# New slots for every task of a chunk in a two-direction Mamba layer with experts, router masking in seven vector instructions, the next chunk's first x and convolution before the chunk's end

## The chip, the cores and the metric

The kernel runs on one core of a Trainium2 chip. Its time is device microseconds of that core for the whole program, from inputs in HBM to the output in HBM. Three runs of the kernel before gave 4744.63, 4747.02 and 4750.57 us; their median, 4747.02 us, is the time before.

## The reference, cut to what matters

Four sequences of 2048 tokens with 256 features go through a selective scan forward and one backward, a projection and a layer norm, then through a layer of eight experts, of which each token takes two, and a shared one, and a second layer norm.

```python
def selective_scan(xc, dt, Bm, Cm, A, Dp):
    def step(h, ins):
        x_t, dt_t, B_t, C_t = ins
        dA = jnp.exp(dt_t[..., None] * A)
        h = dA * h + (dt_t * x_t)[..., None] * B_t[:, None, :]
        return (h, jnp.einsum('bdn,bn->bd', h, C_t))
...
    xi, z = jnp.split(x @ in_W.T, 2, axis=-1)
    xc = silu(causal_conv4(xi) + conv_b)                      # 512 channels
    x_dbl = xc @ xproj_W.T
    dt = softplus(x_dbl[..., :16] @ dt_W.T + dt_b)
    y = (selective_scan(xc, dt, Bm, Cm, A, Dp)) * silu(z)     # 16 states per channel
...
x = layernorm(x + concat(y_fwd, y_bwd) @ proj_W.T + proj_b)
activation = sqrt(softplus(x @ routing_W.T + expert_bias))
combine = the activation of the two largest of 8, else 0
x = layernorm(x + shared(x) + sum_e combine[e] * (silu(x @ rW1[e] + rb1[e]) @ rW2[e] + rb2[e]))
```

Everything is float32.

## The kernel before, in words

**Windows and steps.** The work is cut into 16 chunks of 512 tokens (four sequences of four) and each chunk into two windows, one for each direction `d`. A window scans 512 channels x 16 states x 512 tokens. A tile holds 128 of the 8192 (channel, state) pairs, so a window has `STEPS` = 64 steps, and four steps are a group with one row of B and one of C for each state. A step is

- ScalarE (`window` in `block.scalar`, L622): `da = exp(dt * A)` from `dt_s`, a copy of dt spread over partitions,
- `u = dtx_s * B`: for steps 0 and 1 of a group on VectorE (`times_b`, L878, with B in PSUM), for steps 2 and 3 together on GpSimd (`times_b`, L741),
- VectorE (`scan`, L897): `h = da * h + u` along the 512 tokens, into a ring `h` of 8 tiles. One of the two inputs is always in PSUM: `u_vec` for the first two steps, `da_pool` for the others.
- GpSimd (`times_c`, L752): for each group `p = h * C`, 128 x 2048 elements,
- TensorE: `b_to_psum` (L1081) copies the B row of the next group to PSUM, and `add_up` (L1093, with the skip term in L1090 at each fourth group) adds `p` over the states into `y`. `add_up` for group g comes at step 4(g+2).

VectorE may start group g when `times_c` of group g-2 is done (the ring). ScalarE has three buffers for VectorE's exponentials and two for GpSimd's steps, so it is at most 6 and 4 steps ahead of the scan. GpSimd's `times_b` for group g+2 stands behind its `times_c` of group g.

**The front of the next window.** While a window scans, the other direction's window is prepared (`front`). All of it goes through one PSUM bank, `fb`: TensorE writes it, ScalarE (or VectorE) empties it, and only then may TensorE write it again (`free_fb`). The tasks are, in this order: `x0` to `x3` (projection, TensorE L993) emptied by `X0` to `X3` (L547), each followed by `c0` to `c3` (four taps of the convolution, L984) emptied by `V0` to `V3` (L550); `z0` to `z3` emptied by `Z`; `SX` (Silu of xc, L524); `xp` (L977) emptied by `XP`; `dt0` to `dt3` (L970) emptied by `D`; `SP` (Softplus of dt, L532); `w0` to `w3` (xc to PSUM, L973), which VectorE multiplies into dt as `dx0` to `dx3` (L803); `SZ` (Silu of z, L528). GpSimd's `hs`, `hl` carry three columns between chunks for the convolution. `gate` (L811) multiplies y by silu(z), and `project` (L1008) with `stage_out` (L562) makes four blocks of the output of a window.

**Experts.** Windows of the second to fourth sequence (24 of 32) also run the experts for 256 tokens of the sequence before: sum of both directions, layer norm (`a1`, `a2`, `g1` to `k1` on GpSimd, `b0` to `v1` on VectorE, `n0`, `n1` on ScalarE), transposes `tr`, router `lg`, rank of each expert (`q1` to `q7`), `sp` and `p1` (square root of softplus), `up0` to `up4` emptied by `h0` to `h8`, `SH` (Silu, L594), `ct` and `cb0` to `cb3` (weights to all partitions), `m0` to `m3` (hid times weight, L862), `dn0` to `dn4` (L1071), `s2` (L866), and the second norm (`b2` to `v3`, `g2` to `k2`, `n2`, `n3`). The last eight units (the fourth sequence) run in a tail after the windows.

**What sets the order.** No scheduler: `PE_SLOTS`, `ACT_SLOTS`, `DVE_SLOTS`, `POOL_SLOTS` and the `MOE_` tables say after which of the 64 steps an engine issues a task, and each engine runs its own program in order with waits on semaphores. A slot is a place in an engine's queue, not a time. The DMAs are all issued by SP, in the order of its `window`; `keep_dt` and `keep_dtx` store dt and dt*x to HBM, and `load_spread` loads them back spread over partitions.

## Time and profile before

| | us |
|---|---|
| median of three runs | 4747.02 |
| profiled execution, its own time | 4752.86 |
| its span | 4751.1 |
| TensorE busy | 3928.7 (83%) |
| VectorE busy | 3683.2 (78%) |
| ScalarE busy | 2505.5 (53%) |
| GpSimd busy | 3809.4 (80%) |
| mean granted TensorE clock | 0.885 |

In the profile PE is TensorE's matmuls, PEld its weight loads, DVE VectorE, ACT ScalarE, POOL GpSimd, SPq the queue of SP. "Idle before" is time in which the engine had nothing running, and the arrow names what ended it. A float32 matmul is recorded as two passes. A line number is a line of the kernel before.

### The profile page before, as it was taken

To read this page: it belongs to the slowest core of one execution; us is meant where nothing else is said; L and a number is where in the kernel's file an instruction comes from. 1 tells how busy PE (TensorE), PEld (TensorE's weight loads), DVE (VectorE), ACT (ScalarE), POOL (GpSimd) and SP (SyncE) were. 2 spreads that over 40 slices of the span, in tenths; PEclk is the share of its full clock that TensorE was granted. 3 is DMA by queue.
4 is the path that set the end of the run, shared out by engine and by line. 5 is a ranking of instruction groups with operands and counts; after the bars stand their busy time and mean duration, and the time that the engine had idled before them with its cause. 6 is when DMAs were issued, how large, how long until landed. Compare 5 with 4: busy or idle time off the path is not lost.

```text
span 4751.1 us, 42186 instructions
## 1 busy us (share of the span) xinstructions
PE 3928.7 (83%) x12818; PEld 1702.1 (36%) x12818; DVE 3683.2 (78%) x4072; ACT 2505.5 (53%) x4085; POOL 3809.4 (80%) x1677
## 2 busy tenths in 40 slices
PE   6788888877888888888888888888888888887787
PEld 2222222222333333333333333333333333333466
DVE  1788888888888888788888888888888888889611
ACT  2555555555555555555555555555555556554422
POOL 1788888888988888898888898888889888889721
PEclk8888888888898899898899989889998889998777
DMA  3233333234433332334343343333334334324300
GB/s 138 111 131 131 117 130 125 105 115 150 153 142 138 141 140 106 146 143 158 122 156 128 114 153 142 139 140 140 117 143 146 147 128 151 138 102 153 108 0 18
DMA packets 169433, 606.46 MB, mean 128 GB/s; under 512 B 16731, under 2 KB 66917, under 8 KB 121590
## 3 DMA queue, kind: packets, MB, share of 16 engines
q1 hardware_dynamic: 169206, 603.77, 34.7%
q8 instruction: 101, 1.65, 0.1%
q14 instruction: 126, 1.03, 0.1%
HBM read 508.81 MB, written 94.90 MB: 127 GB/s over the span
## 4 chain that ended last, share of the span: by engine, by line
PE 38%; DVE 20%; POOL 19%; issue 12%; ACT 10%; DMA 1%; DVEq 0%; SPq 0%; POOLq 0%; ACTq 0%
POOL p L752 10%; DVE h L897 10%; PE fb L984 6%; PE fb L993 6%; PE mb L1071 5%; POOL u_pool L741 5%; DVE u_vec L878 4%; PE y L1093 4%; PE mb L1008 3%; PE fb L977 3%; PE b_ps L1081 2%; ACT da_pool L622 2%; DVE small L856 1%; ACT xc L524 1%; DVE small L848 1%
## 5 line engine op out<-in xcount | busy, mean ns | idle before, releaser
L752 POOL TENSOR_TENSOR p<-h,c_rows 128x2048 f32<-128x2048 f32 x512 | 2315.3, 4522 | 569.8 <-DVE h L897 569.5
L897 DVE TENSOR_TENSOR_SCAN h<-da_vec,state,u_vec 128x512 f32<-128x512 f32 x1024 | 1310.5, 1280 | 417.5 <-ACT da_vec L622 305.7
L897 DVE TENSOR_TENSOR_SCAN h<-da_pool,state,u_pool 128x512 f32<-128x512 f32 x1024 | 1265.5, 1266 | 200.0 <-ACT da_pool L622 193.0
L741 POOL TENSOR_TENSOR u_pool<-spread,b_rows 128x1024 f32<-128x1024 f32 x512 | 1209.3, 2362 | 47.9 <-DMA spread<-dtx_d 47.9
L622 ACT ACTIVATE da_pool<-spread,a_neg 128x512 f32<-128x512 f32 x1024 | 698.9, 683 | 738.0 <-DVE h L897 737.2
L1081 PE MATMUL b_ps<-b_rows,ident 128*128 128x512 f32 x1024 | 635.7, 707 | 188.4 <-DVE u_vec L878 187.2
L622 ACT ACTIVATE da_vec<-spread,a_neg 128x512 f32<-128x512 f32 x1024 | 722.2, 717 | 86.7 <-DVE h L897 86.3
L1093 PE MATMUL y<-p,fold 128*32 128x512 f32 x4112 | 648.6, 709 | 138.0 <-POOL p L752 137.9
L878 DVE TENSOR_TENSOR u_vec<-b_ps,spread 128x512 f32<-128x512 f32 x1024 | 704.8, 688 | 17.0 <-PE b_ps L1081 1.8
L993 PE MATMUL fb<-x_t,fw 128*128 128x512 f32 x1024 | 516.8, 628 | 60.4 <-ACT zs L554 30.4
L984 PE MATMUL fb<-xi,fw 128*128 128x512 f32 x1024 | 471.1, 602 | 93.3 <-ACT xi L547 69.7
L1081 PEld LDWEIGHTS b_ps<-b_rows,ident 128*128 128x128 f32 x1024 | 195.0, 210 | 477.0 <-DVE u_vec L878 305.0
L984 PEld LDWEIGHTS fb<-xi,fw 128*128 128x128 f32 x1024 | 188.5, 191 | 346.8 <-issue 218.2
L993 PEld LDWEIGHTS fb<-x_t,fw 128*128 128x128 f32 x1024 | 186.6, 196 | 344.3 <-issue 234.1
L1093 PEld LDWEIGHTS y<-p,fold 128*32 128x32 f32 x4112 | 87.0, 116 | 608.0 <-issue 312.1
L1008 PE MATMUL mb<-out_w,zs 128*128 128x256 f32 x1056 | 261.6, 391 | 2.3 <-ACT stage L562 1.4
L1071 PE MATMUL mb<-wbuf,hid 128*128 128x256 f32 x864 | 243.7, 440 | 0.0
L1008 PEld LDWEIGHTS mb<-out_w,zs 128*128 128x128 f32 x1056 | 193.5, 191 | 89.7 <-issue 66.0
L1041 PE MATMUL mb<-large,wbuf 128*128 128x256 f32 x864 | 216.3, 391 | 6.5 <-DVE small L831 6.5
L973 PE MATMUL fb<-xc,ident 128*128 128x512 f32 x256 | 166.3, 735 | 65.1 <-DVE dt L803 64.4
L1055 PE MATMUL mb<-thin,ident 9*128 9x256 f32 x384 | 154.3, 537 | 69.0 <-DVE hid L862 69.0
L1071 PEld LDWEIGHTS mb<-wbuf,hid 128*128 128x128 f32 x864 | 185.7, 223 | 66.8 <-issue 37.7
(266 smaller groups left out, 3632.7 us busy)
## 6 DMA issues: line engine op xcount, KB each, us to landing
spread<-dt_d SPq DMA_DIRECT2D x128, 1024.0 KB, 6.2
spread<-dtx_d SPq DMA_DIRECT2D x128, 1024.0 KB, 8.3
fw<-in_fw SPq DMA_DIRECT2D x33, 2048.0 KB, 10.3
wbuf<-in_w SPq DMA_DIRECT2D x49, 1152.0 KB, 7.4
b_rows<-bc SPq DMA_DIRECT2D x32, 1024.0 KB, 5.0
dt_d<-dt SPq DMA_DIRECT2D x32, 1024.0 KB, 5.1
dtx_d<-dt SPq DMA_DIRECT2D x128, 256.0 KB, 2.0
c_rows<-bc SPq DMA_DIRECT2D x128, 256.0 KB, 3.7
```

The lines of the kernel that those rows point to most:

```text
L622: nc.scalar.activation(out, dt_s[:, i % 2, s % 4, :], ACT.Exp, scale=a_neg[:, win.d, s:s + 1]).then_inc(s_exp, 1)
L741: nc.gpsimd.tensor_tensor(u_pool[:, at:at + 2, :], dtx_s[:, i % 2, 2:4, :], b_rows[:, e, q:q + 1, :].broadcast_to([P, 2, T]), ALU.mult).th ...
L752: nc.gpsimd.tensor_tensor(p[:, to:to + 4, :], h[:, at:at + 4, :], c_rows[:, q:q + 1, :].broadcast_to([P, 4, T]), ALU.mult).then_inc(s_mul, 1)
L878: nc.vector.tensor_tensor(u_vec[:, :], b_ps[s // 4 % 2][:, :], dtx_s[:, i % 2, s % 4, :], ALU.mult).then_inc(s_u_vec, 1)
L897: nc.vector.tensor_tensor_scan(h[:, s % RING, :], da, u, state[:, win.d, s:s + 1], ALU.mult, ALU.add).then_inc(s_scan, 1)
L984: mm = nc.tensor.matmul(fb[:, :], conv_d[:, i, k, :], xi[:, i % 2, k:k + T], start=(k == 0), stop=(k == TAPS - 1))
L993: mm = nc.tensor.matmul(fb[:, :], in_w[:, k, col:col + P], x_t[:, k, :], start=(k == 0), stop=(k == 1))
L1008: mm = nc.tensor.matmul(mb[:, 0:DM], zs[:, pd, k, t * P:(t + 1) * P], out_w[:, pd, k, :], start=(k == 0 and pd == 1), stop=(k == NT - 1))
L1041: mm = nc.tensor.matmul(ex.mb[:, (e % 2) * UNIT:(e % 2 + 1) * UNIT], w1[:, k, e, :], ex.x1_t[:, k, :], start=(k == 0), stop=(k == 1))
L1071: mm = nc.tensor.matmul(out, ex.hid[:, e - 1, t * P:(t + 1) * P], w2[:, e - 1, :], start=False, stop=(e == EALL))
L1081: nc.tensor.matmul(b_ps[g % 2][:, :], ident[:, :], b_rows[:, e, g % 4, :], start=True, stop=True).then_inc(s_b_ps, 1)
L1093: mm = nc.tensor.matmul(y[SUB * c:SUB * (c + 1), :], fold[:, :], p[:, 4 * (g % P_GROUPS) + c, :], start=False, stop=(q == 3))
```

## The change

All slots get new numbers. In the pairs of matmul and copy, `x` is 6 slots before its copy (was 3), `c` 7 (was 3), `z` 5 or 6 (was 2 or 3), `dt` 5 (was 3). `x0` and `c0` stand at slots -5 and -2, which is steps 59 and 62 of the window before (`following`). `SH` and `SZ`, both at step 46 before, are at 45 and 53. The seven `q` operations become eight: comparisons for each half, written as scalar_tensor_tensor with a factor 1.0, the sum over the row as before, and `q8`, which does on VectorE what `q7` and GpSimd's `p2` did (select rank below 1.5 and multiply by the root). `g2` to `k2` and `n2`, `n3` move into the next window. On SP the stores and loads of the front get another order. The copies of B to PSUM stay on TensorE.

```diff
 PE_SLOTS = table(
-    (0, "x0"), (3, "c0"), (5, "x1"), (7, "c1"), (9, "x2"), (11, "c2"), (13, "x3"), (15, "c3"), (17, "z0"), (18, "z1"),
-    (20, "xp"), (24, "dt0"), (25, "dt1"), (28, "dt2"), (29, "dt3"), (32, "z2"), (33, "z3"),
+    (-5, "x0"), (-2, "c0"), (1, "x1"), (3, "c1"), (6, "x2"), (9, "c2"), (12, "x3"), (15, "c3"), (19, "z0"),
+    (22, "xp"), (26, "dt0"), (28, "dt1"), (30, "dt2"), (32, "dt3"), (34, "z1"), (37, "w0"), (40, "z2"), (42, "w1"),
...
 ACT_SLOTS = table(
-    (3, "X0"), (6, "V0"), (8, "X1"), (10, "V1"), (12, "X2"), (14, "V2"), (16, "X3"), (18, "V3"), (19, "Z0"), (20, "Z1"),
-    (20, "SX"), (24, "XP"), (27, "D0"), (28, "D1"), (31, "D2"), (32, "D3"), (33, "SP"), (34, "Z2"), (36, "Z3"),
-    (46, "SZ"))
-DVE_SLOTS = table((37, "dx0"), (41, "dx1"), (43, "dx2"), (45, "dx3"))
+    (1, "X0"), (5, "V0"), (7, "X1"), (10, "V1"), (12, "X2"), (16, "V2"), (18, "X3"), (22, "V3"), (22, "SX"),
+    (25, "Z0"), (28, "XP"), (31, "D0"), (33, "D1"), (35, "D2"), (37, "D3"), (38, "SP"), (40, "Z1"), (45, "Z2"),
+    (50, "Z3"), (53, "SZ"))
+DVE_SLOTS = table((39, "dx0"), (44, "dx1"), (49, "dx2"), (52, "dx3"))
...
                 load_spread(win, 1, 0)
                 gone, next_one = neighbour(win, -1), neighbour(win, 1)
+                part_store(win, 0)
                 if gone:
                     unit_store(gone)
-                for t in range(4):
-                    part_store(win, t)
+                part_store(win, 1)
+                part_store(win, 2)
                 load_spread(win, 2, 0)
+                part_store(win, 3)
                 if not win.last:
                     put_rows(win)
                     load_b(win)
-                    keep_dt(win)
                 load_spread(win, 3, 0)
                 if not win.last:
-                    load_front(win)
-                    keep_dtx(win, 0)
+                    keep_dt(win)
                 if experts:
                     load_w2(win)
                 if not win.last:
-                    for i in range(1, NT):
-                        keep_dtx(win, i)
+                    keep_dtx(win, 0)
+                    keep_dtx(win, 1)
                     load_spread(win, 0, 1)
+                    load_front(win)
+                    keep_dtx(win, 2)
+                    keep_dtx(win, 3)
                     for q in range(2):
                         load_c(win, q)
...
-                    if name in ("q1", "q2"):
-                        op = nc.vector.tensor_tensor(out[:, :, :, :], other, own, cmp)
...
-                            op = nc.vector.tensor_tensor(ge, ge, before[:, :], ALU.mult)
...
-                            op = nc.vector.tensor_scalar(ex.chosen[:, :, :], ex.rank[:, :, :], 1.5, None, ALU.is_lt)
+                    if int(k) <= 4:
+                        op = stt(out[:, t, :, :], other, 1.0, own, ALU.mult, cmp)
...
+                        if name == "q5":
+                            op = stt(same, same, 1.0, before[:, :], ALU.mult, ALU.mult)
+                        elif name == "q6":
+                            op = stt(gt, gt, 1.0, same, ALU.mult, ALU.add)
...
+                            op = stt(ex.comb[:, :, 0:NEXP], ex.rank[:, :, :], 1.5,
+                                     ex.root[:, :].rearrange("p (t e) -> p t e", t=2), ALU.is_lt, ALU.mult)
...
+                    if after:
+                        for name in PE_SLOTS.get(s - STEPS, ()):
+                            front(after, name)
```

ScalarE around the Silu of xc (L524 before, L535 after), steps 18 to 22. `zs<-fb` are the copies Z0 and Z1, `xc<-fb` is V3, `large<-mb` is xt. Before:

```order
L550 ACTIVATE xc<-fb,conv_b 128x512
L569 ACTIVATE state<-h,carry 128x4
L622 ACTIVATE da_pool<-spread,a_neg 128x512
L554 COPY zs<-fb 128x512
L622 ACTIVATE da_vec<-spread,a_neg 128x512
L554 COPY zs<-fb 128x512
L524 ACT_TABLE_LOAD
L524 ACTIVATE xc<-xc 128x2048
L585 COPY large<-mb 128x512
L622 ACT_TABLE_LOAD
L622 ACTIVATE da_vec<-spread,a_neg 128x512
```

With the change, steps 22 to 25:

```order
L561 ACTIVATE xc<-fb,conv_b 128x512
L535 ACT_TABLE_LOAD
L535 ACTIVATE xc<-xc 128x2048
L580 ACTIVATE state<-h,carry 128x4
L633 ACT_TABLE_LOAD
L633 ACTIVATE da_pool<-spread,a_neg 128x512
L573 COPY stage<-mb 128x256
L633 ACTIVATE da_vec<-spread,a_neg 128x512
L596 COPY large<-mb 128x512
L633 ACTIVATE da_vec<-spread,a_neg 128x512
L565 COPY zs<-fb 128x512
```

The Silu stands right behind V3, without a z copy in front of it, and xt is outside the two table loads.

VectorE in the router, from `lg` (`small<-mb,router_b`) on. `h<-` is a scan, which this listing names like the new router instructions. Before:

```order
L831 TENSOR_TENSOR small<-mb,router_b 128x16
L897 SCALAR_TENSOR_TENSOR h<-da_pool,state,u_pool 128x512
L842 TENSOR_TENSOR small<-small 128x128 x2
L897 SCALAR_TENSOR_TENSOR h<-da_pool,state,u_pool 128x512
L846 TENSOR_TENSOR small<-small 128x128
L878 TENSOR_TENSOR u_vec<-b_ps,spread 128x512
L897 SCALAR_TENSOR_TENSOR h<-da_vec,state,u_vec 128x512
L848 TENSOR_TENSOR small<-small,before 128x128
```

With the change:

```order
L843 TENSOR_TENSOR small<-mb,router_b 128x16
L908 SCALAR_TENSOR_TENSOR h<-da_pool,state,u_pool 128x512
L855 SCALAR_TENSOR_TENSOR small<-small 128x64 x2
L889 TENSOR_TENSOR u_vec<-b_ps,spread 128x512
L908 SCALAR_TENSOR_TENSOR h<-da_vec,state,u_vec 128x512
L855 SCALAR_TENSOR_TENSOR small<-small 128x64 x2
L889 TENSOR_TENSOR u_vec<-b_ps,spread 128x512
L908 SCALAR_TENSOR_TENSOR h<-da_vec,state,u_vec 128x512
L859 SCALAR_TENSOR_TENSOR small<-small,before 128x128
L908 SCALAR_TENSOR_TENSOR h<-da_pool,state,u_pool 128x512
L861 SCALAR_TENSOR_TENSOR small<-small 128x128
```

Two comparisons of 128 elements are four of 64, and all six stand closer together.

TensorE at the end of a window, from the last but one B copy on (`b_ps<-b_rows`); `fb<-x_t` is an x, `fb<-xi` a convolution, `mb<-wbuf` the down projection. Before, x0 and c0 come with the new window:

```order
L1081 MATMUL b_ps<-b_rows,ident 128x512
L1093 MATMUL y<-p,fold 32x512 x4
L1081 MATMUL b_ps<-b_rows,ident 128x512
L1093 MATMUL y<-p,fold 32x512 x4
L993 MATMUL fb<-x_t,fw 128x512 x2
L984 MATMUL fb<-xi,fw 128x512 x4
L1081 MATMUL b_ps<-b_rows,ident 128x512
```

With the change:

```order
L1082 MATMUL mb<-wbuf,hid 128x256 x8
L1004 MATMUL fb<-x_t,fw 128x512 x2
L1092 MATMUL b_ps<-b_rows,ident 128x512
L1104 MATMUL y<-p,fold 32x512 x4
L995 MATMUL fb<-xi,fw 128x512 x4
L1092 MATMUL b_ps<-b_rows,ident 128x512
L1104 MATMUL y<-p,fold 32x512 x4
L1004 MATMUL fb<-x_t,fw 128x512 x2
```

x0 is in front of the last B copy of the window, and c0 behind it.

## Rows read from the trace of the kernel before

**Rows 1.** The page: busy time, share and instructions of each engine.

```profile
PE 3928.7 (83%) x12818; PEld 1702.1 (36%) x12818; DVE 3683.2 (78%) x4072; ACT 2505.5 (53%) x4085; POOL 3809.4 (80%) x1677
```

**Rows 2.** Timeline, VectorE: L903 opens each window (start us, us, ...).

```profile
238.22 0.13 DVE L903 COPY carry<-carry_tab 128x1 f32<-128x1 f32 x1
...
1122.51 0.13 DVE L903 COPY carry<-carry_tab 128x1 f32<-128x1 f32 x1
...
4340.89 0.13 DVE L903 COPY carry<-carry_tab 128x1 f32<-128x1 f32 x1
```

**Rows 3.** Stages: length, busy PE, PEld, DVE, ACT, POOL, clock, DMA share, GB/s.

```profile
744.00:871.00 127.00, 102.14 (x300) 33.89 (x296) 104.51 (x107) 69.53 (x111) 110.40 (x41) 0.86 0.34 125
2522.00:2662.00 140.00, 116.85 (x395) 51.17 (x394) 115.89 (x128) 77.92 (x128) 119.33 (x53) 0.91 0.37 137
```

**Rows 4.** Groups of GpSimd's instructions, 2521.8 to 2661.6 us: busy, mean | idle before.

```profile
L752 POOL TENSOR_TENSOR p<-h,c_rows 128x2048 f32<-128x2048 f32 x16 | 72.4, 4524 | 18.2 <-DVE h L897 18.2
...
L719 POOL TENSOR_SCALAR small<-small 128x2 f32<-128x2 f32 x2 | 0.4, 222 | 1.8 <-DVE small L828 1.7
```

**Rows 5.** Timeline, GpSimd, the same window: start us, us, ..., [idle before].

```profile
2579.93 4.53 POOL L752 TENSOR_TENSOR p<-h,c_rows 128x2048 f32<-128x2048 f32 x1 [10.36 <-DVE h L897]
...
2589.60 4.51 POOL L752 TENSOR_TENSOR p<-h,c_rows 128x2048 f32<-128x2048 f32 x1 [2.79 <-DVE h L897]
...
2598.56 4.53 POOL L752 TENSOR_TENSOR p<-h,c_rows 128x2048 f32<-128x2048 f32 x1 [2.13 <-DVE h L897]
...
2605.36 2.94 POOL L722 TENSOR_TENSOR small<-small,half 128x16 f32<-128x16 f32 x1
...
2608.62 4.53 POOL L752 TENSOR_TENSOR p<-h,c_rows 128x2048 f32<-128x2048 f32 x1
...
2615.42 4.52 POOL L752 TENSOR_TENSOR p<-h,c_rows 128x2048 f32<-128x2048 f32 x1
```

**Rows 6.** Timeline, VectorE, the same window.

```profile
2522.69 1.28 DVE L897 TENSOR_TENSOR_SCAN h<-da_vec,state,u_vec 128x512 f32<-128x512 f32 x1
...
2529.16 1.28 DVE L897 TENSOR_TENSOR_SCAN h<-da_vec,state,u_vec 128x512 f32<-128x512 f32 x1
...
2573.04 1.28 DVE L897 TENSOR_TENSOR_SCAN h<-da_vec,state,u_vec 128x512 f32<-128x512 f32 x1 [5.75 <-ACT da_vec L622]
...
2581.97 2.63 DVE L848 TENSOR_TENSOR small<-small,before 128x128 f32<-128x128 f32 x1
...
2655.68 0.69 DVE L866 TENSOR_TENSOR large<-large,mb 128x512 f32<-128x512 f32 x1 [3.29 <-PE mb L1071]
```

**Rows 7.** Timeline, ScalarE, the same window, steps 19 and 20.

```profile
2564.03 0.58 ACT L554 COPY zs<-fb 128x512 f32<-128x512 f32 x1 [2.70 <-PE fb L993]
...
2567.30 1.28 ACT L524 ACT_TABLE_LOAD   x1
2568.59 1.91 ACT L524 ACTIVATE xc<-xc 128x2048 f32<-128x2048 f32 x1
...
2570.99 1.28 ACT L622 ACT_TABLE_LOAD   x1
```

**Rows 8.** Instructions of L848 and L856 in windows and tail: duration ns min/median/max, first and last start.

```profile
L848 DVE TENSOR_TENSOR small<-small,before x24: 2627/2635/2645, 1182.1 to 4389.6; 128x128 f32<-128x128 f32 x24
L848 DVE TENSOR_TENSOR u_pool<-u_pool,before x8: 291/292/294, 4499.1 to 4633.4; 128x128 f32<-128x128 f32 x8
...
L856 DVE TENSOR_SCALAR small<-small x24: 2699/2703/2708, 1191.6 to 4399.1; 128x16 f32<-128x16 f32 x24
L856 DVE TENSOR_SCALAR u_pool<-u_pool x8: 174/174/176, 4500.0 to 4634.4; 128x16 f32<-128x16 f32 x8
```

**Rows 9.** DMAs to landing: the store of dt (L369), then the load of fw (L395).

```profile
DMA to landing us min/median/max: 4.3/5.1/5.4
...
DMA to landing us min/median/max: 8.3/10.3/13.6
```

**Rows 10.** Stage with its granted clock (columns as in rows 3).

```profile
2628.00:2638.00 10.00, 7.41 (x18) 3.03 (x18) 9.60 (x11) 4.89 (x9) 10.00 (x4) 0.50 0.53 212
```

More of the change, by code:

```diff
@@ L262, in neighbour, with following @@
             if not 2 * NCH <= k < 2 * NCHUNK:
+                return None
+            return Window(k // 2, k % 2, k // 2 // NCH, k // 2 % NCH)
+        def following(win):
+            k = 2 * win.j + win.d + 1
+            if k >= 2 * NCHUNK - 1:
                 return None
@@ L764, in window @@
                             front(win, name)
+                    if gone:
+                        for name in MOE_POOL.get(STEPS + s, ()):
+                            expert(gone, name)
                     if experts:
@@ L786, in rest_of_it @@
             def rest_of_it():
+                for name in ("g2", "e2", "r2", "k2"):
+                    expert(neighbour(Window(NCHUNK, 0), -1), name)
                 pool.wait_ge(s_scan, Window(NCHUNK, 0).at(s_scan, STEPS, -1))
@@ L833, in expert @@
                 elif kind == "q":
-                    other = ex.logit[:, :, :].unsqueeze(2).broadcast_to([P, 2, NEXP, NEXP])
-                    own = ex.logit[:, :, :].unsqueeze(3).broadcast_to([P, 2, NEXP, NEXP])
                     f = "p t e o -> p (t e o)"
-                    gt, ge = ex.cmp_gt[:, :, :, :].rearrange(f), ex.cmp_ge[:, :, :, :].rearrange(f)
-                    if name in ("q1", "q2"):
+                    gt, same = ex.cmp_gt[:, :, :, :].rearrange(f), ex.cmp_eq[:, :, :, :].rearrange(f)
@@ L840, in expert @@
+                    stt = nc.vector.scalar_tensor_tensor
+                    if int(k) <= 4:
                         dve.wait_ge(ex.m_dve, win.unit(ex.m_dve, MDVE_AT["lg"]))
-                        out, cmp = (ex.cmp_gt, ALU.is_gt) if name == "q1" else (ex.cmp_ge, ALU.is_ge)
-                        op = nc.vector.tensor_tensor(out[:, :, :, :], other, own, cmp)
+                        t = (int(k) - 1) // 2
+                        other = ex.logit[:, t, :].unsqueeze(1).broadcast_to([P, NEXP, NEXP])
+                        own = ex.logit[:, t, :].unsqueeze(2).broadcast_to([P, NEXP, NEXP])
+                        out, cmp = (ex.cmp_gt, ALU.is_gt) if k in "13" else (ex.cmp_eq, ALU.is_equal)
+                        op = stt(out[:, t, :, :], other, 1.0, own, ALU.mult, cmp)
@@ L1097, in window @@
             def window(win, experts):
+                after = following(win)
                 for s in range(STEPS):
@@ L1124, in _ @@
             w0 = Window(None, 1)
-            for s in range(STEPS):
-                for name in PE_SLOTS.get(s, ()):
+            for s in sorted(PE_SLOTS):
+                for name in PE_SLOTS[s]:
                     front(w0, name)
@@ L1142, in _ @@
             pe.wait_ge(s_set_dve, 7)
+            for s in range(-STEPS, 0):
+                for name in PE_SLOTS.get(s, ()):
+                    front(Window(0, 0, 0, 0), name)
             b_to_psum(w0, 0, 1)
```

53 lines of the change are left out of this document (23 added, 30 removed), and 1 row of the table PE_SLOTS.

## Prediction

> **What bounds the kernel now.** I read the page first, then one window of each kind on each engine. The page [rows 1] shows three engines busy for 78% to 83% of the span, so no engine is the bound by itself, and the question is who waits for whom. The starts of the windows [rows 2] cut the span into stages: a first window of 137.9 us, seven windows without expert work at (1122.5 - 238.2) / 7 = 126.3 us each, 23 windows with expert work at (4340.9 - 1122.5) / 23 = 139.9 us each, a last window, and a tail. What the change is worth is decided in the 23.
>
> In such a window GpSimd is busy for 119.3 us of 140 [rows 3]. Its steady rate, when it waits for nothing, is one group of four steps (times_c, then times_b) every 2615.42 - 2608.62 = 6.80 us [rows 5]; 16 groups are 108.8 us, and the rest is small work. VectorE, when it waits for nothing, does a group in 2529.16 - 2522.69 = 6.47 us [rows 6]. So both would run at nearly the same pace, GpSimd a little slower, and a window of about 119.7 us is GpSimd's floor. It takes 139.9 because GpSimd stands idle 18.2 us before times_c and 1.7 before g2, 19.9 together, always for VectorE [rows 4]: 10.36, 2.79 and 2.13 us of it lie in steps 20 to 32 [rows 5], 1.7 before g2, and 2.9 in three pieces, near steps 16 and 53 and at the window's end.
>
> Who holds up VectorE there? **The 10.36 us**: ScalarE waits 2.70 us for the z0 matmul, copies, waits again for z1, loads the Silu table (1.28), runs Silu (1.91), copies x1 transposed, and loads the Exp table again (1.28) [rows 7]; no exponential comes between 2565.2 and 2572.3, and VectorE waits 5.75 us for one [rows 6]. Before that it had already lost four waits of 1.0 to 2.4 us behind ScalarE, which sat in its fixed order waiting for a convolution or a projection. **The 2.79 and 2.13 us**: two tiny router instructions on VectorE, the product with `before` (L848) and the comparison with 1.5 (L856), take 2.64 and 2.70 us in all 24 windows, but 0.29 and 0.17 us in the tail [rows 8]. The first ends at 2584.60 [rows 6], when GpSimd's times_c of 2579.93 + 4.53 ends, so it waits for the running GpSimd instruction. **The 1.7 us**: VectorE waits 3.29 us for the last down projection before it adds it (L866) [rows 6], and GpSimd's g2 stands in its queue behind that.
>
> **The change, part by part.**
>
> *ScalarE slots.* A copy follows its matmul now by 5 to 7 slots, where it was 2 to 4. ScalarE runs ahead of VectorE: an exponential waits for the scan that frees its buffer, 6 steps back or 4. So its slot s comes near VectorE's step s-5, and old offsets of 2 to 4 made ScalarE wait for TensorE, while the new ones land after the matmul. The Silu block loses both z copies: from the free buffer of step 22 it is exp 0.69, V3 0.69, 1.28, 1.91, 1.28, exp 0.68, 6.5 us with a little overlap, against about 7 us that VectorE needs for the steps between. Of the 10.36 us I leave 0.7, for the lg matmul: `tr` waits for the fourth staging copy at slot 23, behind the Silu, and VectorE's `lg` at 22 then waits about 2 us, as it does now, mostly out of its lead. That lead is at most 6.80 + 2.36 - 6.47 = 2.7 us (GpSimd's group and one times_b, less VectorE's group), and it regrows by only 0.33 us a group.
>
> *Silu of hid and of z apart.* They shared one table load at step 46; now they stand at 45 and 53. That is one Silu and one Exp load more in each of 23 windows, 2 x 1.28 = 2.6 us [rows 7]. ScalarE is busy for 77.9 us of 140 [rows 3]; a block of load, Silu, load is 4.5 us, less than the 5 or more steps that the buffers hold. I cost it at nothing; without that cover it would be 2.6 us a window.
>
> *Router on VectorE.* The old six operations from L842 to L850 and L856 hold 0.28 x 2 + 0.27 + 2.64 + 0.45 + 2.70 us. The new ones are seven scalar_tensor_tensor instructions, all with both inputs in SBUF, and GpSimd loses p2 (0.2 us). The trace has no such instruction on these tiles. Low end: as in the tail, 0.17 to 0.29 us each, 1.7 us together, so VectorE gains 4.9 and both idles of GpSimd (4.9 us) go. High end: each waits for the running GpSimd instruction, up to 4.52 us. I take the low end, narrowly, because the scan (L897), also an instruction with tensor, scalar and tensor, takes 1.28 us whether GpSimd is busy or not [rows 6]; but it always has one input in PSUM, so both ends stay in. The Trainium skill, "SBUF — State Buffer", section "Who interferes with whom", speaks against it: a VectorE instruction with two SBUF inputs contends with a GpSimd instruction that reads SBUF, whatever its form. By that, the time would be that of rival A.
>
> *Steps 36 to 53.* Here VectorE has dx0 to dx3, m0 to m3, two gates and the new q8, about 0.6 us each over the scans: 5.9 us in five groups. It regains 5 x 0.33, and p1 (2.94 us on GpSimd [rows 5]) gives it its lead back just before. Added is a wait: dt is stored after the third spread load on SP, and its Softplus moved from slot 33 to 38, while dx0, which overwrites dt, moved only from 37 to 39. From the free buffer of step 38, Softplus is done after about 3.9 us and VectorE reaches dx0 after about 8.2; the store lands in 5.1 us [rows 9] and 0.4 to issue, so VectorE waits at least 1.2 us. In the old order it had 11.5 us for that. Together GpSimd idles 3 us here (now about 1).
>
> *Window's end.* g2, e2, r2, k2 move to step 3 of the next window, n2 and n3 to step 13, so the 1.7 us and the piece behind it (0.7) go. m3 to s2 is 8 slots instead of 7, which takes 1.7 of the 3.29 us. VectorE's s2 and statistics still cost more than it has: I leave 1.8.
>
> *x0 and c0 early, on TensorE.* They stand before the window's end, after dn4. The queue behind x0 is the B copy of step 64, with four steps in hand. x_t and fw are now loaded behind the first spread load, all after step 48; fw lands in 8.3 to 13.6 us [rows 9] and x0 comes about 16 us later. TensorE is busy for 116.9 us at 0.91 of full clock [rows 3], about 107 us at full clock, so it fits into 127, but the groups with steps 8 to 15 hold about 9 us each against 6.8. For that and for stretches at half clock (the granted clock was 0.50, the 1.2 GHz level, in a stretch where TensorE had waited for GpSimd's and VectorE's products [rows 10]) I add 2 us.
>
> **Sum.** An expert window: 119.7 + 0.7 + 3 + 1.8 + 2 = 127.2, say 127. A window without experts: GpSimd is busy for 110.4 us of 127 [rows 3]; with the dt store, no p1 to give the lead back, and c0 in a stretch of slow clock, I add 5.6: 116. The first window has 138 - 12. The last one, without the next front, loses the router waits: -5. Prologue and tail: nothing (x0 and c0 come before the first B copy now, some us later; the tail's router had no waits). So -12 - 7 x 10.3 - 23 x 12.9 - 5 = -386 us. The profiled execution took 4752.9 us with a span of 4751.1; the median of the three runs is 4747.0, 0.1% less. Forecast: **4747 - 387 = 4360 us**.
>
> **Rivals.**
>
> *A: the new router instructions wait for GpSimd* (0.30). For: [rows 8], since every router operation that met a busy GpSimd waited. Against: the three at L842 and L846 were short, but GpSimd was idle just then. In the new order q1 finds a busy GpSimd: q1 waits out its lead, q2 the next times_c (4.5 us), q3 the next times_b, and then GpSimd has run dry and idles while VectorE does steps 24 to 27, 5.2 us. q8 adds little. So 132.7 a window: 4360 + 23 x 5.5 + 5 = 4491 us.
>
> *B: the chain through the one bank fb is late* (0.20). x0, X0, c0, V0, x1 and so on to w3 are 42 hops in order. If TensorE's 9 us groups or the early loads put each window back by what four ScalarE waits cost now (about 6 us), expert windows take 133 and the others 121: 4360 + 23 x 6 + 7 x 5 = 4533 us. For: ScalarE waited for the convolution again and again, and TensorE's load is unchanged. Against: the offsets grew by 3 slots everywhere.
>
> *C, the other side: slower* (0.05). The same wait as A without running dry: seven instructions each held for a whole times_c, 7 x 4.52 = 31.6 us on a VectorE that needs about 115 us (115.9 busy [rows 3], less 4.9, and some 4 of short gaps between instructions): 147 a window, 4747 + 24 x 7 = 4915 us. It decides from a mean wait of (140 - 115) / 7 = 3.6 us. Against: GpSimd needs VectorE's scans and can't stay busy meanwhile.
>
> *D: the bound was elsewhere and nothing moves* (0.01). 4747 us. GpSimd's idle time is named, so I hardly believe it.
>
> **How the numbers follow.** The forecast has 0.44: 4360 us, by itself 4290 to 4430 (expert windows of 124 to 130). With A and B the range is 4280 to 4550; outside lie C, D and the edges. A measurement of this kernel tells 0.2% (9 us) from nothing. Faster by more than that: the forecast, A, B and most edges, 0.93; within it 0.02; slower 0.05.
>
> **What the new profile would show.** Right: windows 127 us apart; GpSimd's idle time in a window under 8 us; no wait of VectorE for an exponential over 2 us near step 22; the new router instructions near 0.2 us each; VectorE's dt product waiting for the dt_d store; a wait before s2 under 2 us; 46 more table loads on ScalarE. Wrong: a router instruction of 2 to 4.5 us (A); ScalarE still waiting for TensorE's fb, or TensorE waiting for fw at x0 (B).

## The result, and the profile after

The changed kernel takes **4714.5 us** (median of 4 runs, 4709.8 to 4721.3) where the kernel before takes 4746.6 on the same chip: ratio **0.9932**, 95% interval 0.9915 to 0.995. It is faster, but by 32 us and not by 387; 4360 was forecast, and 4714.5 lies outside the range. The profiled execution has a span of 4707.9 us.

The page of the changed kernel, sections 1 and 5, answers to [rows 1] and [rows 4]:

```profile
PE 3918.6 (83%) x12818; PEld 1737.4 (37%) x12818; DVE 3690.4 (78%) x4104; ACT 2561.2 (54%) x4131; POOL 3806.4 (81%) x1645
...
L758 POOL TENSOR_TENSOR p<-h,c_rows 128x2048 f32<-128x2048 f32 x512 | 2318.0, 4527 | 404.5 <-DVE h L908 344.3
...
L823 DVE TENSOR_TENSOR zs<-y,zs 128x512 f32<-128x512 f32 x129 | 88.1, 683 | 222.4 <-PE y L1104 222.3
```

The busy times hardly moved. What moved is the list of waits. The next lines are the waits of VectorE (DVE) and of GpSimd (POOL) in the whole changed program: engine, line waiting, what for, us in total, times, longest. The same view of the kernel before follows, with the rows of the same lines.

```profile
DVE zs L823 <- PE y L1104: 222.3, 86, 6.6
DVE u_vec L889 <- PE b_ps L1092: 123.9, 52, 16.9
...
POOL p L758 <- DVE h L908: 344.3, 141, 35.2
POOL small L733 <- ACT small L601: 158.2, 24, 9.1
```

```profile
DVE h L897 <- ACT da_vec L622: 305.7, 101, 6.6
DVE h L897 <- ACT da_pool L622: 193.5, 122, 3.4
...
DVE zs L811 <- PE y L1093: 10.4, 2, 6.6
...
POOL p L752 <- DVE h L897: 569.5, 204, 10.4
```

VectorE had waited 499.2 us for exponentials; in the changed kernel it is 34.9 us for GpSimd's exponentials (`da_pool`), in 24 pieces of at most 1.5, and 1.4 for its own (`da_vec`). That is as forecast, and yet the program is only 32 us shorter. In the place of those waits stand a wait of VectorE for TensorE in `gate` (L823) and one of GpSimd for ScalarE in `p1` (L733).

By the starts of the windows (VectorE's carry copies; windows 0, 1, 8 and 31 start at 103.26, 239.25, 1085.72 and 4281.49 us) the stages came out as follows, against [rows 2]:

| | before | forecast | after |
|---|---|---|---|
| first window | 137.9 | 126 | 136.0 |
| each of 7 windows without experts | 126.3 | 116 | 120.9 |
| each of 23 windows with experts | 139.9 | 127 | 138.95 |
| start of window 31 to the end of the span | 410.2 | 405 | 426.4 |

The profile's columns of one window of each kind (columns as in [rows 3]):

```profile
720.90:844.70 123.80, 99.28 (x297) 35.42 (x296) 104.50 (x108) 69.21 (x110) 110.77 (x41) 0.89 0.34 128
2615.81:2755.60 139.79, 121.06 (x403) 52.70 (x402) 116.12 (x130) 80.19 (x129) 119.03 (x51) 0.91 0.37 136
```

**Three places in the second of these windows.** The gate at VectorE's step 5, and TensorE's queue in front of it (timeline: start, duration, instruction, idle before):

```profile
2629.56 0.69 DVE L823 TENSOR_TENSOR zs<-y,zs 128x512 f32<-128x512 f32 x1 [3.00 <-PE y L1104]
```

```profile
2623.97 3.67 PE L995 MATMUL fb<-xi,fw 128*128 128x512 f32 x8 [0.99 <-ACT xi L558]
2627.48 1.02 PE L1092 MATMUL b_ps<-b_rows,ident 128*128 128x512 f32 x2
2628.43 1.06 PE L1104 MATMUL y<-p,fold 128*32 128x512 f32 x8
```

VectorE's gate needs the last `add_up` of the other direction, which stands at TensorE's slot 4. In front of it, at slot 3, is now c1 (L995, 3.67 us), which itself waited 0.99 us for ScalarE's copy of x1 out of `fb`. The wait is there in every window: the first gate waited 3.0 us on average in both kinds, the second (step 21) 2.6, the third (step 37) 1.85 in windows with experts and nothing in the others, the fourth nothing.

The router at VectorE's steps 23 and 24, and GpSimd beside it:

```profile
2669.26 0.33 DVE L855 SCALAR_TENSOR_TENSOR small<-small 128x64 f32<-128x64 f32 x2
...
2671.54 4.84 DVE L855 SCALAR_TENSOR_TENSOR small<-small 128x64 f32<-128x64 f32 x2
```

```profile
2669.43 4.55 POOL L758 TENSOR_TENSOR p<-h,c_rows 128x2048 f32<-128x2048 f32 x1 [2.73 <-DVE h L908]
2673.94 2.35 POOL L747 TENSOR_TENSOR u_pool<-spread,b_rows 128x1024 f32<-128x1024 f32 x1
...
2681.20 4.52 POOL L758 TENSOR_TENSOR p<-h,c_rows 128x2048 f32<-128x2048 f32 x1 [4.78 <-DVE h L908]
```

q1 and q2 were issued before GpSimd's times_c began at 2669.43 and took 0.33 us together. q3, issued under a running times_c, took 2.53 us, until that ended at 2673.98; q4, issued under the `times_b` of 2673.94, took the rest, until that was over too at 2676.29. Then GpSimd had nothing to do and idled 4.78 us. It is the same in 23 of the 24 expert windows: q3 takes 2.2 to 2.5 us and ends with the times_c, q4 takes 2.4 and ends with the `times_b`. Over the whole program the comparisons in the windows and those in the tail (minimum, median, maximum in ns):

```profile
L855 DVE SCALAR_TENSOR_TENSOR small<-small x96: 199/1260/4551, 1136.2 to 4335.0; 128x64 f32<-128x64 f32 x96
L855 DVE SCALAR_TENSOR_TENSOR u_pool<-u_pool x32: 215/219/223, 4441.5 to 4581.8; 128x64 f32<-128x64 f32 x32
```

And p1, with ScalarE's work in front of the `sp` (L601) that it needs:

```profile
2696.29 0.84 ACT L612 ACTIVATE hid<-mb,b 128x256 f32<-128x256 f32 x2 [1.34 <-PE mb L1052]
...
2697.73 1.28 ACT L543 ACT_TABLE_LOAD   x1
2699.02 1.91 ACT L543 ACTIVATE dt<-dt 128x2048 f32<-128x2048 f32 x1
2700.84 0.20 ACT L601 ACTIVATE small<-small 128x16 f32<-128x16 f32 x1
```

```profile
2701.12 2.93 POOL L733 TENSOR_TENSOR small<-small,half 128x16 f32<-128x16 f32 x1 [6.28 <-ACT small L601]
```

### The profile page after: what moved, and what is told of

Its sections match the earlier page's. It is cut to its first block, busy times and chain, and to the rows that moved or that the text cites. A ratio compares the mean times of both kernels' runs of the same rounds, so it can differ in the third digit from the quotient of the medians.

```text
span 4707.9 us, 42209 instructions
## 1 busy us (share of the span) xinstructions
PE 3918.6 (83%) x12818; PEld 1737.4 (37%) x12818; DVE 3690.4 (78%) x4104; ACT 2561.2 (54%) x4131; POOL 3806.4 (81%) x1645
## 4 chain that ended last, share of the span: by engine, by line
PE 42%; DVE 24%; issue 18%; POOL 10%; ACT 4%; DMA 1%; DVEq 1%; SPq 0%; POOLq 0%; ACTq 0%
DVE h L908 13%; PE fb L995 8%; POOL p L758 7%; DVE u_vec L889 6%; PE y L1104 5%; PE mb L1019 5%; PE fb L1004 5%; PE b_ps L1092 5%; PE mb L1082 4%; DVE small L855 3%; POOL u_pool L747 2%; ACT da_pool L633 1%; PE fb L984 1%; PE mb L1066 1%; PE y L1101 1%
## 5 line engine op out<-in xcount | busy, mean ns | idle before, releaser
L758 POOL TENSOR_TENSOR p<-h,c_rows 128x2048 f32<-128x2048 f32 x512 | 2318.0, 4527 | 404.5 <-DVE h L908 344.3
L889 DVE TENSOR_TENSOR u_vec<-b_ps,spread 128x512 f32<-128x512 f32 x1024 | 707.3, 691 | 173.5 <-PE b_ps L1092 123.9
L1004 PE MATMUL fb<-x_t,fw 128*128 128x512 f32 x1024 | 597.3, 714 | 217.2 <-ACT xc L561 146.9
L1092 PE MATMUL b_ps<-b_rows,ident 128*128 128x512 f32 x1024 | 607.4, 678 | 28.2 <-DVE u_vec L889 28.2
L1104 PE MATMUL y<-p,fold 128*32 128x512 f32 x4112 | 597.4, 655 | 17.9 <-POOL p L758 17.9
L995 PE MATMUL fb<-xi,fw 128*128 128x512 f32 x1024 | 486.8, 619 | 88.9 <-ACT xi L558 88.9
L1004 PEld LDWEIGHTS fb<-x_t,fw 128*128 128x128 f32 x1024 | 202.2, 212 | 539.7 <-issue 244.0
L1052 PE MATMUL mb<-large,wbuf 128*128 128x256 f32 x864 | 264.0, 455 | 95.3 <-ACT hid L612 95.3
L995 PEld LDWEIGHTS fb<-xi,fw 128*128 128x128 f32 x1024 | 192.9, 196 | 383.6 <-issue 221.5
L1019 PE MATMUL mb<-out_w,zs 128*128 128x256 f32 x1056 | 276.2, 407 | 2.3 <-ACT stage L573 1.4
L1052 PEld LDWEIGHTS mb<-large,wbuf 128*128 128x128 f32 x864 | 185.0, 226 | 219.6 <-ACT hid L612 115.5
L823 DVE TENSOR_TENSOR zs<-y,zs 128x512 f32<-128x512 f32 x129 | 88.1, 683 | 222.4 <-PE y L1104 222.3
L580 ACT ACTIVATE state<-h,carry 128x4 f32<-128x4 f32 x512 | 150.6, 294 | 105.0 <-DVE h L908 104.9
```

What stands on the lines that cost most here:

```text
L758: nc.gpsimd.tensor_tensor(p[:, to:to + 4, :], h[:, at:at + 4, :], c_rows[:, q:q + 1, :].broadcast_to([P, 4, T]), ALU.mult).then_inc(s_mul, 1)
L889: nc.vector.tensor_tensor(u_vec[:, :], b_ps[s // 4 % 2][:, :], dtx_s[:, i % 2, s % 4, :], ALU.mult).then_inc(s_u_vec, 1)
L995: mm = nc.tensor.matmul(fb[:, :], conv_d[:, i, k, :], xi[:, i % 2, k:k + T], start=(k == 0), stop=(k == TAPS - 1))
L1004: mm = nc.tensor.matmul(fb[:, :], in_w[:, k, col:col + P], x_t[:, k, :], start=(k == 0), stop=(k == 1))
L1019: mm = nc.tensor.matmul(mb[:, 0:DM], zs[:, pd, k, t * P:(t + 1) * P], out_w[:, pd, k, :], start=(k == 0 and pd == 1), stop=(k == NT - 1))
L1052: mm = nc.tensor.matmul(ex.mb[:, (e % 2) * UNIT:(e % 2 + 1) * UNIT], w1[:, k, e, :], ex.x1_t[:, k, :], start=(k == 0), stop=(k == 1))
```

## The experiments

Every run below was timed in 3 rounds beside the kernel before. The numbers are its median, its ratio to the kernel before with the 95% interval in brackets, and the mean distance between starts of windows, without experts / with experts (changed kernel: 120.9 / 138.95). What a run gained or lost "against the changed kernel" is counted from 4714.5 us; the kernel before took 4746.6 to 4749.8 in every set of rounds. The diffs show only the entries and lines that matter, cut out of their tables.

**e1, the slots alone**: all new slots, but the router as in the kernel before, with p2 on GpSimd.

```diff
-op = stt(out[:, t, :, :], other, 1.0, own, ALU.mult, cmp)
+op = nc.vector.tensor_tensor(out[:, :, :, :], other, own, cmp)
```

> The changed kernel with the router operations of the kernel before (tensor_tensor, tensor_scalar, p2 on GpSimd), in the new slots. Theory 1 (two SBUF inputs wait for GpSimd in any form, so the new form of the router gives nothing back): within 0.5% of the changed kernel, 4700 to 4740 us, and here too one router operation of 2 to 4.5 us in each expert window. Rival (the new form costs more because it has more such instructions, and the slots alone are good): under 4650 us.

4770.0 us, 1.0047 [1.003, 1.0065]; 120.8 / 141.2. Both ideas missed the time: this is 55 us slower than the changed kernel. The windows without experts gain all that the change gains; those with experts lose. In each of the 24 expert windows the subtraction (`q3`, two SBUF inputs) took 4.47 to 4.50 us, a whole times_c, and the comparison with 1.5 took 2.70 again. So the old form waits in the new slots too, as the first idea said, and for longer.

**e2, the router alone**: the kernel before with the new comparisons and q8 in its own slots.

> The kernel before with the seven new router instructions near the old slots. Theory 1: they wait as the old ones did (one of them 2 to 4.5 us), so the time stays within 0.5% of before, 4725 to 4770 us. Rival (my prediction: scalar_tensor_tensor does not wait): each near 0.2 us, GpSimd's idle pieces of 2.79 and 2.13 us gone, 24 x 4.9 = 118 us less, 4630 us.

4761.1 us, 1.0031 [1.0021, 1.0042]; 126.3 / 140.3. This is as the first idea expected. q1 to q4 take 0.19 to 0.22 us each (94 of 96), because GpSimd sits idle for 10.64 us behind ScalarE's block just then, but the product with `before`, now `q5`, takes 2.60 and q8 2.98 us (medians), as in [rows 8]. So the new form by itself removes no wait; in the old order its comparisons merely fell into a pause of GpSimd.

**e3, comparisons with one input in SBUF**: in the changed kernel, q1 to q6 become sums over a row, in the same slots (q7 was one already), so the ranks, and with them the experts' weights, are not those of the reference.

```diff
-op = stt(out[:, t, :, :], other, 1.0, own, ALU.mult, cmp)
+op = nc.vector.tensor_reduce(out[:, t, :, 0], other, AX.X, ALU.add)
```

> The changed kernel with q1 to q7 as sums over the broadcast logits, one SBUF input each, about as many elements (so the weights of the experts are not the reference's). Theory 1: none of them waits, VectorE gets 4.5 us back in each of 24 windows and GpSimd's idle piece of 4.8 us shrinks; if nothing else is late there, 24 x 4.5 = 108 us less than the changed kernel, 4606 us. Rival (TensorE is late in the same steps and takes the place of the lock): less than 50 us less.

4616.1 us, 0.9728 [0.9714, 0.9743]; 121.4 / 134.8. With one input in SBUF 98 us came off the changed kernel, near the 108 expected. 48 of the 96 sums in place of q1 to q4 were issued under a running times_c, and none took more than 0.22 us. The gates still waited 248.0 us in all, p1 171.3.

**e4, p1 two steps later** (and q8, ct, cb0, m0 and SH behind it):

```diff
-(33, "p1"),   (40, "q8")
+(35, "p1"),   (42, "q8")
```

> The changed kernel with GpSimd's p1 two slots later (33 to 35, behind the next times_c and times_b), q8, ct, cb0, SH and m0 one or two slots later. Theory 2 (p1 stands in GpSimd's queue before ScalarE has done sp at slot 38, and holds up times_c): the idle piece of 6.3 to 9.1 us before p1 goes, 3 to 6 us a window, 70 to 150 us less than the changed kernel, 4565 to 4645 us. Rival (GpSimd would wait for VectorE there anyway): within 30 us of the changed kernel.

4731.7 us, 0.9967 [0.9954, 0.998]; 121.4 / 139.75. p1's own wait went from 158.2 to 18.9 us, and the time did not fall; it is 17 us longer, inside the rival's range: GpSimd waited for VectorE's scans 468.1 us instead of 344.3, and the gates 273.9 instead of 222.3. Removing this wait only moved the time to others.

**e5, the gates one VectorE step later**:

```diff
-GATE_SLOTS = {5: 3, 21: 0, 37: 1, 53: 2}
+GATE_SLOTS = {6: 3, 22: 0, 38: 1, 54: 2}
```

> The changed kernel with the four gates one step later on VectorE (6, 22, 38, 54). Theory 3 (TensorE, in its fixed order, comes late to add_up, and VectorE waits for it at the gates): the gate waits of 3.0, 2.9 and 1.5 to 3.3 us shrink by the step between, 1.2 to 2 us each, and the kernel gains 30 to 100 us on the changed one, 4615 to 4685 us. Rival (the wait only moves to the next B copy or to times_c): within 20 us of the changed kernel.

**4544.3 us**, 0.9574 [0.956, 0.9588]; 114.5 / 133.9. Four numbers of the table took off 170 us, where 30 to 100 was expected. TensorE does the same in its queue, but VectorE has one more scan to do before it needs y. Start of a window (VectorE, then TensorE): c1 waits even longer for ScalarE than in the changed kernel, and the gate waits less:

```profile
2385.05 0.69 DVE L823 TENSOR_TENSOR zs<-y,zs 128x512 f32<-128x512 f32 x1 [1.83 <-PE y L1104]
```

```profile
2379.45 3.67 PE L995 MATMUL fb<-xi,fw 128*128 128x512 f32 x8 [2.63 <-ACT xi L558]
2382.96 1.02 PE L1092 MATMUL b_ps<-b_rows,ident 128*128 128x512 f32 x2
2383.91 1.07 PE L1104 MATMUL y<-p,fold 128*32 128x512 f32 x8
```

Over the program the gates wait 103.4 us instead of 222.3. The waits for the B copy fell with them from 123.9 to 29.8, though nothing of b_to_psum was touched. Together they fell by 213 us, so the sum of such waits is not the time they cost. A window without experts became 6.4 us shorter though its gates wait only about 2.4 us less.

TensorE's clock is one thing that came with it. The granted clock 17.4 us after the start of the two windows shown, changed kernel and e5 (columns as in [rows 3]):

```profile
2633.20:2636.70 3.50, 3.50 (x5) 1.14 (x4) 3.23 (x5) 1.38 (x3) 3.50 (x1) 0.51 0.00 0
2388.80:2392.30 3.50, 3.50 (x15) 1.10 (x14) 3.36 (x5) 2.17 (x6) 3.50 (x1) 1.00 0.18 61
```

In the changed kernel TensorE had just waited 3.33 us for V1 before x2; the clock then stood at its 1.2 GHz level in this stretch, in all 23 windows with experts, and x2 took 3.45 us. In e5 it did not wait there, the clock stood at 2.4 GHz in all 23, and x2 took 1.98 us. No run tells which part of the 170 us is the clock's.

**e6, c1 behind the addition** (TensorE's slot 5 in place of 3):

```diff
-(3, "c1"), (6, "x2")
+(5, "c1"), (6, "x2")
```

> The changed kernel with one TensorE slot moved: c1 from 3 to 5, behind the B copy and add_up of step 4. Theory 3: the gate at step 5 waits for that add_up, which stands behind c1 and its wait for X1, so the gate's 3.0 us go in all windows; as much as 31 x 3 = 93 us less than the changed kernel, at least 30. Rival (what is won there is lost in the steps after, because the chain through fb is later): within 20 us.

4600.4 us, 0.9691 [0.9672, 0.971]; 117.4 / 135.3. The same place from the other side, and 114 us, more than the 93 expected: the gate waits fell to 113.3 us, and of this the first gate has nothing left (93.1 in the changed kernel). So c1 in front of add_up is shown as the cause at the first gate, which is worth two thirds of what e5 gives. Left are 53.0 us at step 21, 53.7 at step 37 and 6.6 in the tail. What holds up TensorE at these two steps was not moved by itself.

**e7, two of the four taps left out**: convolutions of half the length in every window, so the output is another one.

> The changed kernel with two of the four convolution taps left out (so the output is not the reference's): 1.7 us less of TensorE for each c, 6.9 us a window, all in steps 62 to 17. Theory 3 (TensorE's own work in these steps makes it late): the waits of VectorE for y and b_ps in steps 5 to 21 (9 us a window) fall by half or more, 100 us or more less than the changed kernel, 4610 us or less. Rival (TensorE is late because it waits for ScalarE in the chain, not because of its load): less than 50 us.

4621.0 us, 0.9737 [0.9721, 0.9754]; 117.0 / 136.9. Less work on TensorE helps too, by 93 us, though its mean granted clock was lower here, 0.881 against 0.895: its queue was late, not only its order unlucky. The waits fell by less than the half that was expected (gates 222.3 to 170.4, B copy 123.9 to 69.9), and the time lies between the two ideas. It gives less than moving the gates by one step.

**e8, one operand of each comparison in PSUM**: the bias is added by a third matmul, so the logits stay in PSUM, and the results of `same` go there too. `q1` to `q7` also stand one or two steps earlier than in the changed kernel, and the first up projection waits for `q7`. The output is the reference's.

```diff
-other = ex.logit[:, t, :].unsqueeze(1).broadcast_to([P, NEXP, NEXP])
+other = ex.mb[:, t * NEXP:(t + 1) * NEXP].unsqueeze(1).broadcast_to([P, NEXP, NEXP])
-out, cmp = (ex.cmp_gt, ALU.is_gt) if k in "13" else (ex.cmp_eq, ALU.is_equal)
+out, cmp = (ex.cmp_gt, ALU.is_gt) if k in "13" else (same4, ALU.is_equal)
```

> The changed kernel with the logits and one comparison in PSUM (the bias by a third matmul), so that q1 to q6 have one input in SBUF and one in PSUM, and up0 waits for q7. The weights stay right. Theory 1: no router instruction before q8 waits for GpSimd, and the time is that of the one-input kernel, 4616 us, within 20. Rival (any read of two operands waits, wherever they are): as the changed kernel, 4715 us.

4630.1 us, 0.9749 [0.9734, 0.9763]; 121.3 / 134.8. That is within the 20 us expected of e3. Windows with experts are as long as there (134.8 both); from the start of the last window to the end it takes 13 us more. The 84 us are not all due to the place of the operands: in their earlier slots only 4 of the 96 comparisons of the windows were issued under a running times_c or `times_b`, so these would mostly have been short with two SBUF inputs too, as in e2. The clean pair is the product with `before` (`q5`), the same instruction of the same size, issued under a times_c in all 24 windows of both kernels. In e2, with both inputs in SBUF, and here, with one in PSUM (the 25th is of the tail):

```profile
L843 DVE SCALAR_TENSOR_TENSOR small<-small,before x24: 2585/2599/2608, 1182.5 to 4398.9; 128x128 f32<-128x128 f32 x24
```

```profile
L859 DVE SCALAR_TENSOR_TENSOR mb<-mb,before x25: 273/275/299, 1142.1 to 4350.4; 128x128 f32<-128x128 f32 x25
```

For the comparisons themselves e13 below has the proof. There 81 of 96 were issued under a running times_c or `times_b`, 35 of them under a times_c, all with one input in PSUM:

```profile
L855 DVE SCALAR_TENSOR_TENSOR small<-mb,small x48: 215/220/226, 1076.9 to 4114.4; 128x64 f32<-128x64 f32 x48
L855 DVE SCALAR_TENSOR_TENSOR mb<-mb,small x48: 206/216/223, 1077.0 to 4116.6; 128x64 f32<-128x64 f32 x48
```

At most 226 ns where the form with two SBUF inputs took up to 4551. With e3 this shows that it is where the operands lie, not the number of instructions.

**e9, control: the kernel before with the late gates.**

> Control of e5: the kernel before, with the four gates one VectorE step later (6, 22, 38, 54) and nothing else. Theory: the late gates of e5 paid only because the new slots put c1, c3 and z0 in front of the additions that the gates wait for. In the kernel before, the gates waited for TensorE only 10.4 us in the whole program, so that is the most there is to win: ratio 0.997 to 1.003. Rival: a gate one step later is worth the same in any order of slots (the engines get more slack), then 50 to 170 us less, ratio 0.965 to 0.99.

4746.3 us, 1.0000 [0.999, 1.0009]. A late gate is worth nothing by itself; it is worth 170 us with the new slots. For the first gate e6 shows why: c1 now stands in front of its addition. The text of the expectation names c3 and z0 too, but c3 stands at slot 15 in both tables, and z0 was in front of the addition of slot 20 before as well (17, now 19). There VectorE's side has changed also: in windows with experts the gate of step 21 ran 52.5 to 53.9 us after the start of the window before, and in the changed kernel 46.9 to 49.9, its own wait included. Which of the two makes that gate wait was not separated.

**e10, late gates and the router of e8.**

> The changed kernel with the late gates of e5 and the router of e8 (logits and one comparison in PSUM). Theory: the two losses are independent, the gate waits sit at steps 5, 21 and 37 and the router's wait at step 23: the expert window falls from 133.9 (e5) by the 4.8 us wait at the router to about 129, times 24 windows, and the time to about 4430 to 4460 us, windows without experts stay at 114.5. Rival: the time that VectorE wins at the router is given back at the next wait (p1 on GpSimd waits for ScalarE's sp, 6.45 us in e5, and would wait 11), then about 4520 to 4545 us.

4511.9 us, 0.9502 [0.9483, 0.9521]; 114.4 / 132.0. A miss by 50 us: the two do not add. e5 took 5.0 us off an expert window, e8 4.1, both together 7.0, and on top of e5 the router is worth 32 us, not 84. The rival had one place right: GpSimd waited 9.1 us before p1 in the window below, where it had waited 6.5 in e5. In the program it is 184.0 instead of 157.8 us, so this place took back 26 us, about half of the miss.

```profile
POOL small L733 <- ACT small L601: 9.1, 1, 9.1
```

**e11, p1 later as well.**

> As e10, with p1 at GpSimd's step 35 in place of 33, and what follows it moved as in e4. Alone (e4) this gave nothing against the changed kernel, since the gates waited more in return. Theory: with the gates and the router out of the way p1's wait of 6.45 us (or the 11 us that e10 may leave) is the latest thing in the expert window: up to 6 us for each of 24 windows less than e10, 4320 to 4400 us. Rival: VectorE's own busy time (116 us of the window) with the waits around dx0, q8 and the masked weights bounds it: within 20 us of e10.

4520.0 us, 0.9525 [0.9511, 0.9539]; 114.5 / 132.15. p1's wait fell from 184.0 to 11.4 us in the program, GpSimd's wait for the scans rose from 149.0 to 303.2. The rival (within 20 us of e10) was right: it is 8 us longer.

**e12, c1 later as well**: the fastest kernel of the study.

> As e11, with the convolution of the second group behind the addition of the step on TensorE (c1 at step 5 in place of 3). In e6 this move alone took 114 us off, but by the gate wait, which the late gates have already taken. Theory: 0 to 40 us less than e11 (what is left of the 1.8 us wait of the first gate). Rival: the queue behind c1 matters for the B copies too, then 60 us or more.

**4492.5 us**, 0.9465 [0.9451, 0.9479]; 114.1 / 131.6. As expected, 28 us less than e11. The waits of VectorE and GpSimd in one of its expert windows, of 132.6 us:

```profile
DVE h L908 <- POOL p L758: 4.9, 3, 2.4
DVE h L908 <- ACT da_pool L633: 3.9, 2, 2.7
DVE small L843 <- PE mb L1040: 3.6, 1, 3.6
DVE dt L815 <- DMA dt_d<-dt: 1.8, 1, 1.8
```

```profile
POOL p L758 <- DVE h L908: 9.5, 7, 3.0
POOL p L758 <- PE y L1106: 2.2, 2, 1.4
```

**e13, the logits and comparisons one or two VectorE steps later, and e14, dx0 and dx1 later too** (41 and 45 in place of 39 and 44), on top of e12 and of e13.

```diff
-(22, "lg"), (22, "q1"), (22, "q2"), (23, "q3"), (23, "q4"), (24, "q5"), (24, "q6"), (25, "q7")
+(24, "lg"), (24, "q1"), (24, "q2"), (24, "q3"), (25, "q4"), (25, "q5"), (26, "q6"), (26, "q7")
```

The first two up projections come one step later as well (26 and 28).

> As e12, with the logits' copy and the comparisons two VectorE steps later (24 to 26 in place of 22 to 25) and the first two up projections one step later (26, 28). In e12 VectorE waits 3.6 us for the logits in each of 24 windows, and GpSimd is kept waiting behind it. Theory: the wait is a single one, its 2.5 to 3.6 us come off every expert window, 60 to 85 us less than e12, about 4410 to 4435 us. Rival: TensorE, GpSimd and ScalarE take the time up elsewhere (GpSimd needs 119 of the 131.6 us, TensorE 114 to 117), then less than 25 us.

4507.7 us, 0.9499 [0.9483, 0.9514]; 114.5 / 132.1. A miss: 60 to 85 us less than e12 was expected, and it is 15 us longer.

> As e13, with VectorE's products dx0 and dx1 later (41 and 45 in place of 39 and 44): dx0 waits 1.5 to 1.8 us for the stored dt in e12. Theory: another 1 to 1.8 us of every window, 30 to 55 us less than e13. Rival: the wait before it, 2.7 us for da_pool (ScalarE is at its Softplus and its two table loads), sets the place and dx0's wait was beside it: within 15 us of e13.

4499.2 us, 0.9471 [0.9457, 0.9485]; 113.3 / 132.1. This is the rival, within 15 us of e13. The wait of 3.6 us for the logits is gone, and so is, in e14, dx0's, and the expert window is no shorter. One window of e13 (132.94 us):

```profile
DVE h L908 <- POOL p L758: 5.2, 4, 2.5
DVE h L908 <- ACT da_pool L633: 5.2, 4, 2.7
DVE u_vec L889 <- PE b_ps L1094: 2.8, 2, 2.5
...
DVE small L843 <- PE mb L1040: 0.2, 1, 0.2
```

```profile
POOL p L758 <- DVE h L908: 8.3, 6, 3.0
POOL p L758 <- PE y L1106: 3.7, 2, 3.2
```

VectorE's waits are spread over GpSimd, ScalarE and TensorE, none over 2.7 us, and GpSimd waits for additions of TensorE, which is busy for 115.7 of 132.9 us. No wait that was taken away here accounts for the 5 us by which these windows exceed 127.

## Why the prediction was wrong, point by point

- **ScalarE's block: right.** VectorE's waits for exponentials fell from 499.2 to 36.3 us. **GpSimd's idle time: not as forecast.** Its wait for the scans fell from 569.5 to 344.3 us only, and in the window shown it stood idle for 139.79 - 119.03 = 20.8 us, where under 8 was forecast; the next points say for what.
- **The step that failed most: "so it fits into 127", for TensorE.** I costed the moved matmuls by when GpSimd or the B copy need TensorE ("the queue behind x0 is the B copy of step 64") and never asked for the third reader of its queue, VectorE's gate at step 5, 21 and 37, which needs the `add_up` of slot 4, 20 and 36. The sum had 2 us for TensorE in an expert window and part of 5.6 in one without. Moving the gates alone is worth 120.9 - 114.5 = 6.4 and 138.95 - 133.9 = 5.05 us (e5): 7 x 6.4 + 23 x 5.05 = 161 of the 170 us. Rival B said that TensorE would be late, at the chain through `fb`, and put 121 on windows without experts; 120.9 came, which is in part luck. The chain has a part: c1 starts 8.2 us after the start of every window from the second on, in the changed kernel and in e5 alike, held by ScalarE's copy of x1. But it cost time only where a gate stood close behind, as e5 (gate later, same chain) and e6 (c1 behind the addition) show. For the gates of steps 21 and 37 the cause in TensorE's queue stays open. Without this error, 116 would have stood as it was: 114.5 in e5.
- **The router: the low end was wrong.** I took 0.17 to 0.29 us for each instruction because the scan is not held up; but the scan always has one input in PSUM, which the prediction itself gave as the caveat, and e3 and e13 show that this is what decides. Rival A described the place to within a pair: q3 and q4 took 4.84 us together and GpSimd then idled 4.78 us (5.2 there). Freeing the router gave 98 us (e3) or 84 (e8) with the gates as they are, and 32 with the late gates (e10); A had 131. The Trainium skill, "SBUF — State Buffer", section "Who interferes with whom", says that a VectorE instruction with two SBUF inputs contends with a GpSimd instruction that reads SBUF, and that one with at most one SBUF input, outside the modes that use both ports, does not. The runs agree for these instructions: up to 4551 ns with two SBUF inputs against at most 226 ns with one (e13). One SBUF input alone was no safeguard, though: the comparison with 1.5 of the kernel before, a tensor_scalar with one, took 2.70 us in the windows and 0.17 in the tail [rows 8]; that it ran in such a mode is not shown. The two-input rule should have had the main case.
- **p1 was costed at nothing.** I counted its 2.94 us as work that gives VectorE its lead back, not that it now waits in GpSimd's queue for `sp`, which stands on ScalarE at slot 38 behind h6, h7 and the Softplus: 6.3 us in the window shown, 158.2 in all. Taken away alone (e4) it gave nothing, and on top of e10 (e11) nothing either, so of the 355 us missing none can be put to it by itself.
- **The dt_d store, s2, the Silu tables:** dx0 waited 1.8 us in the window shown, where at least 1.2 was forecast, but it waited at all in only 7 of the 31 windows with a next front (in 21 of them in e5); s2 waited 0.4 in the window shown and less than 2 in all but the last; the 46 added table loads hold VectorE up nowhere (its longest wait for an exponential is 1.5 us). These held, or cost less than I put down.
- **The first window and the tail: x0 and c0 in front of the first B copy, and the tail's order, were costed at nothing; the stages missed by about 30 us.** In the first window VectorE waits 16.95 us for its first B copy, since TensorE's queue holds x0 (which waits 5.24 us for fw) and c0 there. That window took 136.0, not 126. With the late gates (e5) it took 130.0 though the first wait was still 15.8, so 6 of its 10 us went with the gates, and what the other 4 are was not tried. The tail has a new order too: ScalarE now does h6 and h7 before `sp`, so the router's root waits for four more up projections. From GpSimd's last times_c to the Softplus table load it is 4522.02 - 4467.44 = 54.6 us before and 4472.18 - 4409.07 = 63.1 after, in one of two rounds:

```profile
4519.40 1.74 PE u_vec L1041 x8
4522.02 1.28 ACT L590
```

```profile
4469.56 1.74 PE u_vec L1052 x8
4472.18 1.28 ACT L601
```

  The tail after the last times_c took, from its start, 283.6 us before and 298.8 after; that all 15 us come from this order was not tried.
- **The sum as a whole:** 23 x (138.95 - 127) + 7 x (120.9 - 116) + 10 (first window) + 21 (last window and tail) = 340 of the 355 us; the rest is a start 3 us later and the differences between profiled span and median, 4 us before and 7 after. With gates and router both mended (e10) the expert window is 132.0, not 127. The 5 us left did not go with any of the waits moved in e11 to e14 (131.6 at best); which combination of engines sets them stays open. My floor of 119.7 us plus a list of local waits was too kind to a loop in which three engines each need 111 to 119 of 132 us.
